# An LSTM-like recurrence in two halves: the order of the gates, the tanh and the input projections

### Which function is being tuned?

```python
def step(carry, xs):
    h, c = carry
    xi_t, xf_t, xg_t, xo_t = xs
    i_t = jax.nn.sigmoid(xi_t + h @ V_i)
    f_t = jax.nn.sigmoid(xf_t + h @ V_f)
    g_t = jnp.tanh(xg_t + h @ V_c)
    o_t = jax.nn.sigmoid(xo_t + h @ V_o)
    c_new = h * c + i_t * g_t
    h_new = o_t * jnp.tanh(c_new)
    return ((h_new, c_new), h_new)
```

### What was edited?

ScalarE's order within a step becomes: gates of half 0, output gate of half 0, gates of half 1, tanh of half 0, output gate of half 1, tanh of half 1. VectorE's order follows it, with the product h times c of each half right behind that half's or the other's new state. TensorE puts the projection of gate o between the two finishes and those of c and i behind the second; before it was c and i between them and o behind.

```diff
--- before.py
+++ after.py
@@ -1657,10 +1657,10 @@
                 finish(k, u % 2, 0)
                 if more:
                     self.read.free(pe, base + ((k + 1) * HALVES + (HALVES - 1)))
-                    prime(k + 1, step + 1, (u + 1) % 2, (0, 1))
+                    prime(k + 1, step + 1, (u + 1) % 2, (2,))
                 finish(k, u % 2, 1)
                 if more:
-                    prime(k + 1, step + 1, (u + 1) % 2, (2,))
+                    prime(k + 1, step + 1, (u + 1) % 2, (0, 1))
 
         self.read.free(pe, base + (HALVES - 1))
         prime(0, self.first, 0, (0, 1, 2))
@@ -1671,16 +1671,30 @@
     def scalar(self, act, base):
         cell, banks = self.cell, self.cell.chip.banks
 
+        def open_gates(k, par, s):
+            n = base + (k * HALVES + s)
+            self.summed.ready(act, n * 2)
+            pair = banks[:, 2 * par, :].rearrange("p (g s n) -> p g s n", g=2, s=HALVES)[:, :, s, :]
+            self.opened.done(act.activation(cell.open[:, s, 0:2, :], pair, ACT.Sigmoid))
+
+        def open_out(k, par, s):
+            n = base + (k * HALVES + s)
+            self.summed.ready(act, n * 2 + 1)
+            self.read.done(act.activation(cell.open[:, s, 2, :], cell.sums(par, 2)[:, s, :], ACT.Sigmoid))
+
+        def bound(k, s):
+            n = base + (k * HALVES + s)
+            self.carried.ready(act, n)
+            self.bounded.done(act.activation(cell.g[:, s, :], cell.c[:, s, :], ACT.Tanh, scale=2.0))
+
         def stage(k, step, par):
-            for s in range(HALVES):
-                n = base + (k * HALVES + s)
-                self.summed.ready(act, n * 2)
-                pair = banks[:, 2 * par, :].rearrange("p (g s n) -> p g s n", g=2, s=HALVES)[:, :, s, :]
-                self.opened.done(act.activation(cell.open[:, s, 0:2, :], pair, ACT.Sigmoid))
-                self.summed.ready(act, n * 2 + 1)
-                self.read.done(act.activation(cell.open[:, s, 2, :], cell.sums(par, 2)[:, s, :], ACT.Sigmoid))
-                self.carried.ready(act, n)
-                self.bounded.done(act.activation(cell.g[:, s, :], cell.c[:, s, :], ACT.Tanh, scale=2.0))
+
+            open_gates(k, par, 0)
+            open_out(k, par, 0)
+            open_gates(k, par, 1)
+            bound(k, 0)
+            open_out(k, par, 1)
+            bound(k, 1)
         self.each_step(act, stage)
 
     def vector(self, dve, base, base_h):
@@ -1691,26 +1705,40 @@
             self.stepped.ready(dve, base_h + (k * HALVES + s))
             dve.tensor_tensor(cell.hc[:, s, :], cell.h[:, 1 - par, s, :], cell.c[:, s, :], ALU.mult).then_inc(self.links, 1)
 
+        def enter(k, s):
+            n = base + (k * HALVES + s)
+            self.opened.ready(dve, n)
+            dve.scalar_tensor_tensor(cell.ig[:, s, :], cell.open[:, s, 0, :], -0.5, cell.open[:, s, 1, :], ALU.add, ALU.mult
+                                     ).then_inc(self.links, 1)
+
+        def carry(k, s):
+            n = base + (k * HALVES + s)
+            dve.wait_ge(self.links, n * 2 + (3 - s))
+            self.carried.done(dve.tensor_tensor(cell.c[:, s, :], cell.hc[:, s, :], cell.ig[:, s, :], ALU.add))
+
+        def leave(k, par, s):
+            n = base + (k * HALVES + s)
+            self.bounded.ready(dve, n)
+            if self.stores:
+                self.saved.free(dve, n)
+                dve.sem_inc(cell.paced, 1)
+            self.stepped.done(dve.tensor_tensor(cell.h[:, par, s, :], cell.open[:, s, 2, :], cell.g[:, s, :], ALU.mult))
+
         def stage(k, par, last):
 
-            for s in range(HALVES):
-                n = base + (k * HALVES + s)
-                g, i, o = (cell.open[:, s, gate, :] for gate in range(3))
-                self.opened.ready(dve, n)
-                dve.scalar_tensor_tensor(cell.ig[:, s, :], g, -0.5, i, ALU.add, ALU.mult).then_inc(self.links, 1)
-                dve.wait_ge(self.links, n * 2 + 2)
-                self.carried.done(dve.tensor_tensor(cell.c[:, s, :], cell.hc[:, s, :], cell.ig[:, s, :], ALU.add))
-                if s == 0:
-                    forget(k, par, 1)
-                elif not last:
-                    forget(k + 1, 1 - par, 0)
-                self.bounded.ready(dve, n)
-                if self.stores:
-                    self.saved.free(dve, n)
-                    dve.sem_inc(cell.paced, 1)
-                self.stepped.done(dve.tensor_tensor(cell.h[:, par, s, :], o, cell.g[:, s, :], ALU.mult))
-
-        forget(0, 0, 0)
+            enter(k, 0)
+            carry(k, 0)
+            enter(k, 1)
+            leave(k, par, 0)
+            carry(k, 1)
+            if not last:
+                forget(k + 1, 1 - par, 0)
+            leave(k, par, 1)
+            if not last:
+                forget(k + 1, 1 - par, 1)
+
+        for s in range(HALVES):
+            forget(0, 0, s)
         with dve.Fori(self.first // UNROLL, STEPS // UNROLL - 1) as i:
             for u in range(UNROLL):
                 stage(i * UNROLL + u - self.first if self.first else i * UNROLL + u, u % 2, False)
```

### What did one profiled run look like?

The page is one execution under the profiler, slowest core; times in us unless marked ns, Lnnn a source line. Parts: engine busy times, 40 slices in busy tenths (PEclk is TensorE's granted clock), DMA queues, the critical chain, the costliest instruction groups (busy, mean ns, idle before and its releaser), DMA issues. The chain is left out here.

```text
span 2330.9 us, 48246 instructions
## 1 busy us (share of the span) xinstructions
PE 1800.4 (77%) x11055; PEld 1559.5 (67%) x11055; DVE 1447.2 (62%) x5958; ACT 1288.2 (55%) x3325; POOL 1153.3 (49%) x1812
## 2 busy tenths in 40 slices
PE   6967789866555420999999994676995569999996
PEld 5956688864444320999999993545993348887884
DVE  6965899968787512343433432994127977777776
ACT  5765989944666520665656652543005666665554
POOL 5856777720677775456555554885005630001220
PEclk9989999985555555999999997887556769999998
DMA  4022444421222414222222222557742200000003
GB/s 150 0 74 65 125 121 119 122 70 41 72 80 66 133 53 95 78 72 77 77 74 77 73 68 73 184 172 122 145 72 86 58 10 0 0 0 1 0 0 145
DMA packets 247361, 177.72 MB, mean 76 GB/s; under 512 B 93192, under 2 KB 213318, under 8 KB 247245
## 3 DMA queue, kind: packets, MB, share of 16 engines
q1 hardware_dynamic: 229836, 142.55, 23.3%
q0 software_dynamic: 17408, 33.87, 4.6%
HBM read 123.61 MB, written 54.82 MB: 77 GB/s over the span
## 5 line engine op out<-in xcount | busy, mean ns | idle before, releaser
L1534 POOL DMA_INDIRECT choices<-y,rows x288 | 286.2, 994 | 225.6 <-ACT y L1564 155.4
L1207 POOL DMA_INDIRECT sorted_tokens<-work x256 | 250.4, 978 | 158.8 <-DVE work L1318 81.6
L1597 PEld LDWEIGHTS banks<-w,hidden 128*128 128x128 f32 x2304 | 268.1, 192 | 5.5
L1597 PE MATMUL banks<-w,hidden 128*128 128x128 f32 x2304 | 268.5, 275 | 0.0
L377 PE MATMUL banks<-ident,small 128*128 128x128 f32 x640 | 121.1, 307 | 179.3 <-ACT small L364 134.8
L1647 PEld LDWEIGHTS banks<-small 128*128 128x128 f32 x1536 | 192.9, 191 | 63.2 <-issue 32.0
L1647 PE MATMUL banks<-small 128*128 128x128 f32 x1536 | 225.4, 283 | 11.9 <-ACT small L1681 8.0
L377 PEld LDWEIGHTS banks<-ident,small 128*128 128x128 f32 x640 | 74.8, 154 | 209.8 <-ACT small L364 122.6
L1728 POOL COPY work_again<-small 128x128 f32 x128 | 37.9, 296 | 351.3 <-DVE small L1711 351.3
L1638 PE MATMUL banks<-ab_tiles,small 128*128 (+1 forms) x768 | 210.0, 383 | 1.2 <-DVE small L1911 1.2
L1564 ACT ACTIVATE y<-y,rows 128x128 f32<-128x128 f32 x288 | 92.3, 391 | 196.1 <-DVE y L1518 196.1
(11 more groups left out here) (264 smaller groups left out, 4647.9 us busy)
## 6 DMA issues: line engine op xcount, KB each, us to landing
small<-L_conv_protein_pair SPq DMA_DIRECT2D x128, 256.0 KB
rows<-sorted_tokens SPq DMA_DIRECT2D x72, 260.0 KB, 2.9
work_again<-choices SPq DMA_DIRECT2D x32, 512.0 KB, 3.8
work_again<-L_conv_protein_pair SPq DMA_DIRECT2D x32, 512.0 KB, 7.5
x_tiles<-x SPq DMA_DIRECT2D x32, 256.0 KB, 3.6
work<-x SPq DMA_DIRECT2D x32, 256.0 KB, 2.9
after_mixture<-x_tiles SPq DMA_DIRECT2D x32, 256.0 KB, 2.2
work_again<-after_mixture SPq DMA_DIRECT2D x32, 256.0 KB, 2.7
```

What stands on the lines that cost most here:

```text
L1207: pool.indirect_dma_start(out=self.sorted, out_offset=bass.IndirectOffsetOnAxis(ap=where[:, u % 4, t, k:k + 1], axis=0), in_=rows[:, u % 4 ...
L1534: pool.indirect_dma_start(out=self.out, out_offset=bass.IndirectOffsetOnAxis(ap=rows[:, u, t, E + 1:ROW].bitcast(U32), axis=0), in_=y[:, u ...
L1597: last = pe.matmul(out[:, t * P:(t + 1) * P], hidden[:, u % 2, h, t * P:(t + 1) * P], w2[:, u % 2, h * P:(h + 1) * P], start=h == 0 and t ...
```

### What were the times without the change?

| | |
|---|---|
| median of 3 runs | 2332.87 us (2331.98 to 2334.02) |
| the profiled execution, its own time | 2332.6 us |
| its span in the profile | 2330.9 us |
| PE, PEld, DVE, ACT, POOL busy over the span | 77%, 67%, 62%, 55%, 49% |
| first and last L1702 (new cell) start | 1920.2 us, 2287.1 us, 256 of them |
| 1920 to 2095 us: PE, DVE, ACT busy | 166.42, 131.18, 108.25 of 175 us; granted clock 1.00 |
| 2110 to 2285 us: PE, DVE, ACT busy | 174.26, 131.10, 98.19 of 175 us; granted clock 1.00 |

### What was expected?

TensorE and one latency loop were taken to bound the recurrence together at 2.84 us a step. The new loop's terms gave 3.09; 0.22 us more over 2 x 64 steps, 28 us, made 2361 us, range 2342 to 2373.

### What happened to the run time?

Slower: a run takes 2.3% more time than it did.

The kernel takes 2384.31 us (median of 8 runs, 2380.9 to 2394.03) against 2332.93 us (8 runs, 2330.26 to 2335.11): 1.0231 times as long, interval 1.0212 to 1.025. That is slower, as forecast, but by 51 us where 28 were predicted, and outside the range of 2342 to 2373.

The account below looks back on a forecast made before the run.

Parts of the forecast that it names:

- One loop through both halves: Recurrence step: the first half's loop now runs through both halves, 3.09 us a step against 2.84.
- That ScalarE's reordering is what makes it: ScalarE's queue: gates of the second half move ahead of the first half's tanh; VectorE and half 1 keep some tenths of slack.
- The projections no longer hide the wait for ScalarE's read: TensorE between finishes: free at 1.20 us, but finish 1 waits for the output gate's read and starts at 1.29.
- 3.09 us a step, lowered to 3.06: Step after the change: terms reach 3.09 us, 0.25 over 2.84; 0.22 taken for small overlaps, 28 us in all.
- Finish to gates: From finish of half 0 to its gate sigmoid on ScalarE: 0.68 us, as half 1 showed it before.
- The end of the output gate's read to the second finish: From ScalarE's output sigmoid of half 0 to TensorE's finish of half 1: 0.06 us.
- second finish to gates: From finish 1 on TensorE to its gate sigmoid on ScalarE: 0.68 us, reaching 1.97.
- tanh to product: From the first half's tanh on ScalarE to the product: 0.49 us, before 0.35 more to the next finish.
- 2.84 us for all 2 x 64 steps before: Recurrence before: one step read as 2.84 us, and the added time per step applied to 2 x 64 steps.
- The predicted sum for TensorE's issue: TensorE in a step before: two finishes at 0.77 us each and three projections, 2.84 less a few hundredths.
- The way to a faster kernel: TensorE never waits, step falls to its issue time of about 2.75 us: 2321 us; chance of faster by over 0.2%: 0.05.

### Why the direction was right and the size was not

The changed kernel takes 2384.31 us, 51 us more than before. **The main cause:** the new h of the first half, which the next step starts from, waits for the second half's finish of the same step. ScalarE's queue holds the first half's tanh behind the second half's gates: in a step of the main pass after, the cell is ready at 2197.88 us, but ScalarE waits 0.86 us for the sums of those gates, starts them at 2198.14, and starts the tanh only at 2198.42. ScalarE's waits for TensorE's sums grew from 2.4 to 116.2 us between 1940 and 2280 us. A step went from 2.68 to 3.13 us in the warm pass and from 2.83 to 3.27 in the main pass; the recurrence from 366.9 to 417.3 us, 50.4 of the 51 us. With ScalarE's order alone, all else as before, the kernel took 2407.8 us; VectorE's new order makes the same tie by itself (2397.68 us with it alone).

Point by point:

- *One loop through both halves.* Right. The predicted chain (finish 0, its gates, its output gate, finish 1, its gates, tanh 0, product, finish) is the chain in the trace, in that order.
- *That ScalarE's reordering is what makes it.* Incomplete. VectorE's order makes the same tie by itself: the second half's i times g stands ahead of the first half's new h. With VectorE's order alone the kernel took 2397.68 us, and with ScalarE's order put back in the changed kernel 2383.98 us, where a step of the warm pass stayed at 3.13 us. Only with both orders put back does the tie go: then the kernel took 2358.93 us, and 30.9 of the 50.4 us of recurrence were gone. The prediction gave VectorE slack and no part in it.
- *The projections no longer hide the wait for ScalarE's read.* Right, and smaller than the whole. That kernel of 2358.93 us has TensorE's order alone new: 2.95 us a step with a hole of about 0.23 us ahead of the second finish. Once the halves are tied, though, the early second finish helps: with the projections put back in the changed kernel a step took 3.25 and 3.38 us, not 3.13 and 3.27. In the code that wait keeps the second finish, which writes other columns of the same banks, apart from ScalarE's reads. The Trainium skill, PSUM — Partial Sum Buffer, section PSUM bank collisions raise a hardware error, says that two engines may not be in one bank at once, even in different columns. No run here took that wait away, so nothing here shows what happens without it.
- *3.09 us a step, lowered to 3.06 (0.22 more than before) "with small overlaps that rows of one step can't show".* This step failed, in the main pass: 3.27. Three terms were mis-sized. Finish to gates was taken from a finish whose weights were already loaded while a projection ran (0.68); after the change both finishes start on an idle TensorE and take 0.75 and 0.72. The end of the output gate's read to the second finish was taken as 0.06, from VectorE to TensorE; from ScalarE it is 0.15. Finish to gates 0.07 more, second finish to gates 0.04 more, read to finish 0.09 more, tanh to product 0.02 less: 3.09 + 0.18 = 3.27, the measured step. The terms so corrected add up to the step, so there is no overlap to take off.
- *2.84 us for all 2 x 64 steps before.* This step failed too, and it was the larger one in the warm pass. The one step that was read lay in the main pass. The warm pass ran at 2.68 us: its product followed the tanh after 0.34 us, not 0.49, so its loop had room, and TensorE, which issued its finishes and projections without a hole (2.69 us in the step read), was the limit. A limit of 2.68 that becomes 3.13 loses 0.45 us a step, twice the 0.22 in the sum. The predicted sum for TensorE's issue also gave each finish 0.77; the second took 0.70 in that very step (2153.83 to the projection at 2154.53). Against that, one step in eight of the warm pass, which holds a table load, grew by only 0.08 (4.10 to 4.18).
- *The way to a faster kernel (TensorE never waits, 2321 us).* It did not happen: in the changed kernel TensorE stood idle for 0.24 us ahead of the second finish and 0.21 ahead of the first, 0.45 us of each step of the main pass.

Averaged over five blocks of eight steps the warm pass lost (26.09 - 22.87) / 8 = 0.40 us a step and the main pass (26.13 - 23.06) / 8 = 0.38, not 0.22. From its first new cell of half 0 to its last the warm pass took 205.0 us instead of 179.7 and the main pass 205.8 instead of 180.8: 25.3 and 25.0 of the 50.4 us.

### What carries over to other kernels?

When two independent chains share in-order engines, an order that puts a piece of chain B ahead of a ready piece of chain A makes A wait for all that B waits for. Check it engine by engine: here either of two orders was enough, and undoing ScalarE's alone gave back 7.4 of 50.4 us, undoing VectorE's alone nothing. And read the step in every pass that the change touches, since passes of nearly the same code can have different limits: the warm pass was held by TensorE's issue at 2.68 us and the main pass at 2.83 us by the chain of tanh, new h, i times g and new cell that passes between ScalarE and VectorE.

### What did the runs show of the hardware?

- A finish that starts on an idle TensorE reaches ScalarE's sigmoid 0.72 to 0.75 us after its start (main pass after: 2192.71 to 2193.46 and 2194.16 to 2194.88), against 0.64 to 0.68 when its weights were loaded under the matmuls ahead of it (warm pass before: 2091.96 to 2092.60).
- The wake-up from a ScalarE read to a TensorE matmul took 0.15 us (main pass after: 2194.01 to 2194.16), from a VectorE product 0.06 us (before, main pass: 2154.97 to 2155.03). The first has a second wait and an extra semaphore increment in TensorE's stream; whether these or the engine make the difference was not tried.
- Parts did not add: ScalarE's order alone cost 68.9 us of recurrence, VectorE's alone 57.0, TensorE's alone 19.5, all three together 50.4.
- The warm pass has a load of ScalarE's tables in every block of eight steps, the main pass none, in every kernel:

```profile
2010.71 1.28 ACT L1679 ACT_TABLE_LOAD   x1
```

The gates start right behind it, at 2012.00. The step that holds it is 4.10 us instead of 2.68 before, 1.42 more, and 4.18 instead of 3.13 after, 1.05 more; that part of the load falls into waits that the change brought is likely, and not shown. Nor is all of the 1.42 the load's: the same step ends a block of eight, and in the main pass before, where it holds no load, it is 3.24 us instead of 2.83 and the one behind it 2.75. The Trainium skill, ScalarE: Activation LUTs, section What ACT_TABLE_LOAD costs, has 1283 ns for the load, and the trace agrees. Why only the warm pass has them was not looked into.
